# Attention and its filling work: one group of filling for four steps, with the low parts made among it

**Profiler page.** The page is one execution under the profiler, slowest core; times in us unless marked ns, Lnnn a source line. Parts: engine busy times, 40 slices in busy tenths (PEclk is TensorE's granted clock), DMA queues, the critical chain, the costliest instruction groups (busy, mean ns, idle before and its releaser), DMA issues.

```text
span 2642.5 us, 57189 instructions; the slowest of 8 cores (2633.0 to 2642.5 us)
## 1 busy us (share of the span) xinstructions
PE 2516.1 (95%) x23184; PEld 1310.1 (50%) x23184; DVE 1382.5 (52%) x1801; ACT 941.8 (36%) x1142; POOL 164.3 (6%) x254
## 2 busy tenths in 40 slices
PE   5999999999999999999999999999987989899996
PEld 4755555555555555555555555554433434344442
DVE  3545546555564655555566545556545643333333
ACT  3334433443443344344334433343222321222222
POOL 0000000000000000000000000000413222100101
PEclk8999999999999999999999999999988999999998
DMA  9833332223223232332322322224212013101112
GB/s 272 291 125 107 115 105 89 85 101 121 89 85 121 96 114 85 105 107 98 109 81 89 118 99 89 85 85 149 84 45 92 33 60 128 48 17 48 56 41 80
DMA packets 44750, 260.66 MB, mean 99 GB/s; under 512 B 4816, under 2 KB 4816, under 8 KB 34256
## 3 DMA queue, kind: packets, MB, share of 16 engines
q1 hardware_dynamic: 44496, 257.00, 28.1%
HBM read 201.40 MB, written 55.57 MB: 97 GB/s over the span
## 4 chain that ended last, share of the span: by engine, by line
PE 92%; DVE 2%; issue 2%; DMA 2%; ACT 1%; POOL 0%; SPq 0%; DVEq 0%; ACTq 0%; POOLq 0%
PE pb L412 19%; PE pb L414 18%; PE pb L413 18%; PE pb L507 15%; PE pb L527 10%; PE pb L539 6%; PE pb L531 4%; PE pb L511 2%; DMA arena<-x_blk 1%; PE pb L429 1%; DVE arena L857 0%; DVE arena L816 0%; DVE bnst L818 0%; ACT arena L1007 0%; DMA arena<-x_scr 0%
## 5 line engine op out<-in xcount | busy, mean ns | idle before, releaser
L412 PE MATMUL pb<-arena 128*128 128x128 bf16 (+2 forms) x3968 | 1036.4, 286 | 55.0 <-DVE arena L686 17.3
L413 PE MATMUL pb<-arena 128*128 128x128 bf16 (+2 forms) x3968 | 1033.6, 285 | 0.0
L414 PE MATMUL pb<-arena 128*128 128x128 bf16 (+2 forms) x3968 | 1032.6, 285 | 0.0
L1007 ACT ACTIVATE arena<-pb,mneg 128x1024 f32<-128x1024 f32 (+7 forms) x640 | 582.5, 961 | 989.1 <-PE pb L507 594.6
L786 DVE TENSOR_TENSOR arena<-arena 128x1024 bf16<-128x1024 f32 (+7 forms) x640 | 652.4, 1039 | 335.3 <-ACT arena L1007 333.8
L412 PEld LDWEIGHTS pb<-arena 128*128 128x128 bf16 x3968 | 388.4, 98 | 293.4 <-issue 133.9
L414 PEld LDWEIGHTS pb<-arena 128*128 128x128 bf16 x3968 | 388.6, 98 | 181.2 <-issue 4.4
L413 PEld LDWEIGHTS pb<-arena 128*128 128x128 bf16 x3968 | 388.9, 98 | 157.1 <-issue 3.3
L507 PE MATMUL pb<-arena 64*128 64x512 bf16 (+7 forms) x3840 | 423.2, 343 | 6.0 <-DVE arena L764 5.9
L527 PE MATMUL pb<-arena 128*64 128x512 bf16 (+7 forms) x2560 | 349.6, 356 | 0.4 <-DVE arena L793 0.4
L507 PEld LDWEIGHTS pb<-arena 64*128 64x128 bf16 x3840 | 147.7, 94 | 234.9 <-issue 126.0
(11 more groups left out here) (78 smaller groups left out, 1202.8 us busy)
## 6 DMA issues: line engine op xcount, KB each, us to landing
arena<-x_scr SPq DMA_DIRECT2D x56, 2048.0 KB, 9.6
arena<-x_blk SPq DMA_DIRECT2D x16, 1024.0 KB, 17.0
x_scr<-arena SPq DMA_DIRECT2D x8, 2048.0 KB, 12.1
arena<-w_post SPq DMA_DIRECT2D x28, 512.0 KB, 6.1
w_scr<-arena SPq DMA_DIRECT2D x28, 512.0 KB, 3.6
arena<-qkv_wP SPq DMA_DIRECT2D x24, 512.0 KB, 12.3
arena<-x_own SPq DMA_DIRECT2D x16, 512.0 KB, 3.3
arena<-w_scr SPq DMA_DIRECT2D x4, 2048.0 KB, 18.9
```

The source lines that it names most:

```text
L412: e.matmul(out, lh, rh, start=start, stop=False)
L413: e.matmul(out, lh, rl, start=False, stop=False)
L414: return e.matmul(out, ll, rh, start=False, stop=stop)
L1007: e.activation(out=at[:, i % 4, :, o:512], in_=ps[:, 2 * par:2 * par + 2, o:512], func=AF.Exp, bias=mneg[:, p:p + 1], scale=0.125).then_in ...
```

**Starting point.**

| what | us |
|---|---|
| median of 3 runs (lowest, highest) | 2667.79 (2645.55, 2992.19) |
| the profiled execution, its time | 2644.1 |
| span of the slowest core (2), range over the cores | 2642.5, 2633.0 to 2642.5 |
| busy: TensorE, VectorE, ScalarE | 2516.1, 1382.5, 941.8 |
| TensorE busy in 600 to 1000 us, at a granted clock of 1.00 | 394.23 of 400 |
| TensorE busy in 1850 to 2050 us (the last pair), clock 0.92 | 171.99 of 200 |
| mean of a full low part on VectorE (L786), of an exponential (L1007) | 1.039, 0.961 |
| values and key sums of two steps on the timeline (903.99 to 906.01 us) | 2.02 |

**Computes.**

```python
def _L0_attn_ref(data, qkv_w, qkv_b, out_w, out_b):      # data (4, 4096, 1024), 16 heads of 64
    qkv = jnp.einsum('btc,oc->bto', data, qkv_w) + qkv_b
    q, k, v = jnp.split(qkv, 3, axis=2)
    ...
    att = jnp.einsum('bhqd,bhkd->bhqk', q, k) * scale
    att = jnp.where(causal[None, None, :, :], att, -jnp.inf)
    att = jax.nn.softmax(att, axis=-1)
    out = jnp.einsum('bhqk,bhkd->bhqd', att, v)
    ...
    return jnp.einsum('btc,oc->bto', out, out_w) + out_b
def _L0_ffn_ref(x, U1, V1, b1, U2, V2, b2):              # rank 256, hidden 4096
    P = jnp.einsum('bsd,dr->bsr', x, U1)
    H = jax.nn.gelu(jnp.einsum('bsr,rf->bsf', P, V1) + b1)
    Q = jnp.einsum('bsf,fr->bsr', H, U2)
    return jnp.einsum('bsr,rd->bsd', Q, V2) + b2
x = _layernorm(x + _L0_attn_ref(x, ...), axis=-1)
x = _layernorm(x + _L0_ffn_ref(x, ...), axis=-1)
```

**Patch.**

`group_pulls(i)` is the filling of four steps, i to i+3, for i divisible by four, and 0 elsewhere. TensorE and ScalarE take all of it after the scores (exponentials) of i and i+1, and none with those of i+2 and i+3. VectorE takes a quarter of it, makes low(i), takes another quarter, makes low(i+1), and takes the rest; low(i+2) follows, and low(i+3) stands at the start of the next group. Until now each low(i) came after the units of step i.

```diff
+def group_pulls(i):
+
+    return sum(pulls(k) for k in range(i, i + 4)) if i % 4 == 0 else 0
...
@@ tensor_program
             if i < ALL:
                 scores(i)
                 scores(i + 1)
-                for _ in range(pulls(i) + pulls(i + 1)):
+                for _ in range(group_pulls(i)):
                     next(fill, None)
             if i > 0:
                 values(i - 2)
...
@@ vector_program
-            if 0 < i <= ALL:
+            if 0 < i <= ALL and i % 4 == 0:
                 low(i - 1)
             if i - 3 in ENDS:
                 sums(ENDS[i - 3])
-            if i < ALL:
-                for _ in range(pulls(i)):
+            if i < ALL and i % 4 == 0:
+
+                part = group_pulls(i) // 4
+                for _ in range(part):
                     next(fill, None)
                 low(i)
-                for _ in range(pulls(i + 1)):
+                for _ in range(part):
                     next(fill, None)
+                low(i + 1)
+                for _ in range(group_pulls(i) - 2 * part):
+                    next(fill, None)
+            elif i < ALL:
+                low(i)
             if i - 1 in ENDS:
                 copy_out(ENDS[i - 1])
...
```

**Effect.** New time over old: 1.0251, so slower.

| what | before | after |
|---|---|---|
| median, us | 2667.43 | 2744.51 |
| ratio, with its 95% interval | | 1.0251 [1.0135, 1.0367] |
| the same pair of kernels on a second chip, medians | 2682.62 | 2726.33 |
| ratio there | | 1.0209 [1.018, 1.0239] |
| profiled execution, median span of each die | 2639.5, 2640.7 | 2724.2, 2703.3 |

2665 us with a range to 2698 had been predicted. Every kernel has executions in which one die runs at a lower clock than the other and much longer; the ratios leave these out, so they are not the quotients of the medians.

The account below looks back on a forecast made before the run. TensorE was taken to bound the kernel, busy 394.23 of 400 us. Terms -16 + 13 + 15 + 7 - 4 + 6 = +21 on the profiled 2644.1 gave 2665 us, range 2632 to 2698.

Parts of the forecast that it names:

- Fewer switches between filling and attention, -16: On TensorE, 157 groups of filling removed, each saving one change of product shape at 0.10 us: 16 us saved.
- K tile to squares-and-Q tile, +13: Squares-and-Q tile waits on the K tile before it in one group, three times per pair, 1.4 us each: +13 us.
- Spread tile to V tile, +15: One spread tile per pair before its V tile in one group: 5.0 us against 2.7 of Q products, 2.2 each, +15.
- Limit products, +7: The three limit products of a pair fall into one group: 1 us each as an estimate, +7 us.
- The scores' wait on the last V tile, -4: Waits of scores on the last V tile, 4.3 us before the change, go: -4 us.
- The last pair, +6: In the last pair one more transposition follows its layernorm chain in one group; such waits last up to 9.3 us: +6.
- Exponentials do not bind in groups without filling: In groups without filling, values and sums of two steps take 2.0 us before the next scores, so exponentials should not bind.

**Why the prediction was wrong.**

**The main cause.** TensorE is busy for 99% of the seven pairs before the change, so every new stop adds to the time. The filling (the products that make K, Q and V of the next pair) has two PSUM banks, and before the change the attention of two steps often stood between tiles that need the same bank. With the filling of four steps in one group, TensorE reaches the next tile before its bank has been read out. On one core of the die that kept its clock the time rose by 67.0 us: 51.2 in the seven pairs, 15.2 in the last pair and behind it. The proof is a pair of kernels whose last pair is as before the change. With twenty groups of eight or nine units in each of the seven pairs the kernel took 2693.39 us; with twenty groups whose ends are placed between those tiles it took 2630.35 us, 0.4% faster than the kernel before, with pairs of 236.4 us in place of 244.9 to 248.3 and of 238.8 before the change.

The prediction put 2665 us, a sum of +21, where that core rose by 67. Its sign and its main cause were right. What failed is the sum: the saving from fewer switches, the largest term on the other side, was put too high (about +11 us of the miss), three of the waits were put too low (the K tile's read-out +7, the limit products +7, the last pair +9), one too high (-5), and two costs stood at nothing: the clock (+10) and the accumulator's copy (+7). Point by point, for one core (before to after):

- *Fewer switches between filling and attention, -16.* This step failed. In the kernel with the moved group ends, 0.7 us per pair are left for twenty fewer switches once its waits are counted, an estimate of 0.035 each, so about 5 in all. The prediction took the 0.10 us between filling and values as gone. But for the steps on the diagonal, behind which eight of the twenty removed groups of a pair stood, the scores end in a mask product over all 128 rows, and going on to values costs what going on to filling does not. Timeline of TensorE, the kernel before, then the changed one:
```profile
611.96 0.23 PE L511 MATMUL pb<-mask,ident 128*128 128x64 bf16 x2
612.03 0.22 PE L412 MATMUL pb<-arena 128*128 128x128 bf16 x1
...
615.74 0.23 PE L516 MATMUL pb<-mask,ident 128*128 128x64 bf16 x2
615.90 0.64 PE L532 MATMUL pb<-arena 128*64 128x512 bf16 x4
```
 Values start 0.16 us after the first of two mask products, where filling had started 0.07 us after it. That takes back most of the 0.10 us there.
- *K tile to squares-and-Q tile, +13.* The Q tile, whose bank also takes the sums of squares, waits until the K tile is read out. Three such waits per pair, as foretold, 21 in all, but 1.6 us each and not 1.4, and the first pair, which had none before, has them too: 13.5 us became 33.4, +20. The prediction's reading was right that the K tile, later in its group, no longer waits behind exponentials; what is left is ScalarE's 0.69 and VectorE's 0.75 us in series and their start-up, less the 0.43 us of the two products that spread the softmax sums over a bank.
- *Spread tile to V tile, +15.* The V tile waits for the reciprocals that read the spread sums. Six waits of 1.6 us, 9.8; the prediction had 2.2 us in each of seven pairs, but the first pair has no such tile.
- *Limit products, +7.* These are three small products per pair, with VectorE between the first two and VectorE and GpSimd before the third. The third alone waits 2.0 us per pair, 14.0 in all. The term, 1 us per pair, was an estimate with no row behind it. It left out that the low part of a weight (1.23 us) stands ahead of the reductions on VectorE, before GpSimd's 1.3 us.
- *Nothing for the clock.* This step was missing. Behind the 2.0 us stop for the third limit product the granted clock fell to half (1.2 of 2.4 GHz) in five of seven pairs on that core, and once behind a K tile's stop of 1.92 us: six stretches of 3.4 us, each making its pair 1.6 us longer (246.5 in place of 244.9), 10 us in all. With the third limit product moved behind a break, the four cores of the undisturbed die of a second chip had none in the seven pairs; in the changed kernel they had three or four each. The length of a stop does not decide it alone: the stops of 2.2 to 2.3 us of the kernel before, six per core, were followed by one in 4 of 48 cases. The Trainium skill ("TensorE: Matmul & The Clock Gate", Part 1, What's actually happening) has two clocks, 1.2 GHz when idle and 2.4 GHz when busy; the trace agrees, with 128-wide products 0.11 us apart at a granted clock of 0.50 and 0.055 apart at 1.00. That core shows these two only; the cores of the other die also ran at 0.81, for some 160 us.
- *The accumulator's copy, taken as hidden.* The prediction did not price it: the values that open a query group wait until VectorE has copied the accumulator bank, which the filling after the scores used to hide. In the seven pairs one wait of 0.4 us became 11 waits, 7.1 us.
- *The scores' wait on the last V tile, -4.* It fell by 4.3 us (5.9 to 1.6).
- *The last pair, +6.* It was 15.2 with what follows. Groups of 15 or 16 units expose the layernorm chain, the transposition's banks and the accumulator's copy, and the clock falls behind stops. From the first exponential of that pair on, half-clock stretches grew from 62.3 to 77.2 us, which costs about half the difference, 7 us. TensorE's waits in the last pair and the start of the FFN, the kernel before, then the changed one:
```profile
PE pb L570 <- DVE arena L825: 25.4, 3, 9.3
...
PE pb L570 <- DVE arena L816: 3.6, 6, 0.6
...
PE pb L575 <- DVE arena L830: 27.6, 3, 10.2
...
PE pb L575 <- DVE arena L821: 7.5, 8, 1.6
PE pb L532 <- DVE arena L798: 4.5, 3, 2.1
PE pb L417 <- DVE arena L720: 4.4, 2, 2.4
```
 The last two had been 0.4 us and none. With the old grouping in the last pair alone the kernel took 2693.39 us, 1.8% above the kernel before, and the last pair was back near its old length. These waits and the clock add up to more than 15 us, and how they divide it was not tried.
- *Exponentials do not bind in groups without filling.* Right for the change. With the moved group ends and the groups two steps later they did, 37 short waits, 6.8 us, and that kernel took 2637.2 us.

The terms for the seven pairs, the switches by the estimate, the others as measured: -5 (switches) +20 (K tile) +10 (V tile) +14 (limit products) +10 (clock) -4 (scores) +7 (accumulator) = +52, against 51.2 us seen. VectorE's new order has little part in it: with both low parts made before any filling the kernel took 2701.87 us, still 2.1% above the kernel before.

**What to carry to other kernels.**

Where an engine is 99% busy, interleaved work is worth more as cover for the read-outs of few banks than the switches it costs: list for each pair of tiles in the same bank what stands between them, and cut groups at the boundaries of tiles and of cross-engine chains, not at equal counts. Price a switch in both directions and in every form it takes before multiplying it by a count. A chain over three engines that returns to the busy one needs a break in front of its consumer, and its stop can cost more than its length through the clock.

**What the runs showed of the hardware.**

- In the changed kernel a stop of 2.0 us, with small products before it, was followed by 3.4 us at half clock in five of seven pairs on core 6, and in three to five on the other undisturbed cores of both chips; a pair with that stretch took 1.6 us more. None of the 1.6 us stops on core 6 was followed by one; one of 1.92 us was.
- With the low parts made first, the stop for GpSimd took 1.4 us and was not followed by one on any of eight cores, and a stop of 2.0 us later in the pair was, 27 times in 48. In the kernel before, stops of 2.2 to 2.3 us were, 4 times in 48. What makes the difference was not tried.
- The four cores of one die ran at a granted clock of 0.81 from about 60 to 222 us in the profiled execution of the changed kernel, those of the other at 1.00 over the same time, with the same program. What set it off was not tried.
- A change from scores (64 rows, no mask) to filling or to values cost the same, 0.31 us from the last score product to the next start. From a full-width mask product it was 0.03 us to a filling product and 0.12 to a value product (medians over 400 to 1700 us). The kind of product on both sides sets the price.
